# Slots of two tiles and 2 MB transfers in a streaming covariance-attention kernel

## What was changed

A slot now holds two neighbouring tiles (a group) of one channel block, and the ring has 12 such slots in the same memory. A load or a store moves a whole slot, 128 rows of 16 KB, except that the last group of each image is loaded tile by tile, and the first group of each image, and the last group of the last image, are stored tile by tile. A second set of semaphores counts the second tile of a slot where it travels alone. A refill waits for all stores of its slot; the lag of four blocks stays, but is one block in the first image. The computation is unchanged but for where in a slot it finds its columns.

```diff
     PAIR = 2 * CHUNK
     HALVES = TILE // PAIR
-    UNITS = TILES * KB
-    SLOTS = 24
+    GROUP = 2
+    GROUPS_M = TILES // GROUP
+    SLABS = GROUPS_M * KB
+    SLOTS = 12
     CYCLE = 3
-    LOADS_A_CYCLE = CYCLE * UNITS // SLOTS
+    LOADS_A_CYCLE = CYCLE * SLABS // SLOTS
     CYCLES = IMAGES // CYCLE
-    REFILLS = IMAGES * UNITS - SLOTS
     LOAD_LAG = 4
+    FIRST_LAG = 1
     LAG = 2
     LAST = TILES - 1
-    assert KB == 2 and HALVES == 2 and CYCLES * CYCLE == IMAGES - 1 and CYCLE * UNITS % SLOTS == 0
+    assert KB == 2 and HALVES == 2 and CYCLES * CYCLE == IMAGES - 1 and CYCLE * SLABS % SLOTS == 0
...
         return (k + r) % HALVES
     def slot(image, n, k):
-        return (image[1] * UNITS + n * KB + k) % SLOTS
+        return (image[1] * SLABS + n // GROUP * KB + k) % SLOTS
+    def columns(n, part, size):
+        return bass.ts(n % GROUP * (TILE // size) + part, size)
     def marks(image, n, k):
-        return image[0] * (16 * LOADS_A_CYCLE) + 16 * ((image[1] * UNITS + n * KB + k) // SLOTS + 1)
-    def unit(u):
-        i, rest = divmod(u, UNITS)
-        return (i // CYCLE, i % CYCLE), rest // KB, rest % KB
+        return image[0] * (16 * LOADS_A_CYCLE) + 16 * ((image[1] * SLABS + n // GROUP * KB + k) // SLOTS + 1)
+    def second_marks(image):
+        return 16 * (image[0] + image[1] // CYCLE + 1)
+    def whole(g):
+        return [(GROUP * g, GROUP, k) for k in range(KB)]
+    def by_tile(g):
+        return [(n, 1, k) for n in range(GROUP * g, GROUP * (g + 1)) for k in range(KB)]
+    def blocks_stored(slab):
+        i, rest = divmod(slab, SLABS)
+        g, k = divmod(rest, KB)
+        return (i * TILES + g * GROUP) * KB + (GROUP * KB - KB + k + 1 if g == 0 else GROUP * (k + 1))
     SOFTMAX_SCALE = 1.0 / (M * float(IC) ** 0.5)
...
             return ctx.enter_context(nc.semaphore(name))
-        ring = sb("ring", [P, SLOTS, TILE])
+        ring = sb("ring", [P, SLOTS, GROUP * TILE])
         y_sb = sb("y_sb", [P, 2, CHUNK])
         t_sb = sb("t_sb", [P, CHUNK])
         GROUPS = CHUNK // P
...
         ps_v = ps_s[:, 256:256 + C]
         x_loaded = [sem(f"x_loaded{s}") for s in range(SLOTS)]
+        x_loaded_second = [sem(f"x_loaded_second{s}") for s in range(SLOTS)]
         stored = [sem(f"stored{s}") for s in range(SLOTS)]
+        stored_second = [sem(f"stored_second{s}") for s in range(SLOTS)]
         weights_loaded = sem("weights_loaded")
         zeroed = sem("zeroed")
         ident_ready = sem("ident_ready")
...
         def spare(n):
-            return (IMAGES * UNITS + n) % SLOTS
+            return (IMAGES * SLABS + n // GROUP) % SLOTS
         def shift_of(image, n, r):
-            return ring[:, spare(n), bass.ts(r, PAIR)] if is_last(image) else shift[:]
+            return ring[:, spare(n), columns(n, r, PAIR)] if is_last(image) else shift[:]
         block = ctx.enter_context(nc.Block())
         @block.sync
         def _(sp):
-            def load(u):
-                image, n, k = unit(u)
+            given = [[0, 0] for _ in range(SLOTS)]
+            def load(image, n, tiles, k):
                 s = slot(image, n, k)
-                sp.dma_start(ring[:, s], x_blocks[number(image), :, k, bass.ts(n, TILE)]).then_inc(x_loaded[s], 16)
-            def store(u):
-                image, n, k = unit(u)
+                part = ring[:, s, n % GROUP * TILE:(n % GROUP + tiles) * TILE]
+                loaded = x_loaded_second if n % GROUP else x_loaded
+                sp.dma_start(part, x_blocks[number(image), :, k, n * TILE:(n + tiles) * TILE])\
+                    .then_inc(loaded[s], 16)
+            def store(image, n, tiles, k):
                 s = slot(image, n, k)
+                last = n + tiles - 1
                 if k == 0:
-                    sp.wait_ge(out_added, FREE + dve_blocks(image, n) + ROUNDS)
+                    sp.wait_ge(out_added, FREE + dve_blocks(image, last) + ROUNDS)
                 else:
-                    sp.wait_ge(shift_added, FREE + act_blocks(image, n) + len(act_rounds(image)))
+                    sp.wait_ge(shift_added, FREE + act_blocks(image, last) + len(act_rounds(image)))
                     if not is_last(image):
-                        sp.wait_ge(out_added, FREE + dve_blocks(image, n) + DVE_BLOCKS)
-                sp.dma_start(out_blocks[number(image), :, k, bass.ts(n, TILE)], ring[:, s]).then_inc(stored[s], 16)
-            def refill(u):
-                image, n, k = unit(u)
-                sp.wait_ge(stored[slot(image, n, k)], marks(image, n, k))
-                load(u + SLOTS)
-            for u in range(SLOTS):
-                load(u)
-            refilled = 0
-            for u in range(IMAGES * UNITS):
-                store(u)
-                catch_up = u % UNITS == UNITS - 1 or u == REFILLS - 1
-                free = u + 1 if catch_up else u + 1 - LOAD_LAG
-                while refilled < min(free, REFILLS):
-                    refill(refilled)
-                    refilled += 1
+                        sp.wait_ge(out_added, FREE + dve_blocks(image, last) + DVE_BLOCKS)
+                part = ring[:, s, n % GROUP * TILE:(n % GROUP + tiles) * TILE]
+                given[s][n % GROUP] += 16
+                sp.dma_start(out_blocks[number(image), :, k, n * TILE:(n + tiles) * TILE], part)\
+                    .then_inc((stored_second if n % GROUP else stored)[s], 16)
+            def loads_of(g):
+                return by_tile(g) if g == GROUPS_M - 1 else whole(g)
+            def stores_of(image, g):
+                return by_tile(g) if g == 0 or is_last(image) and g == GROUPS_M - 1 else whole(g)
+            def refill(slab):
+                i, rest = divmod(slab, SLABS)
+                g, k = divmod(rest, KB)
+                image = divmod(i, CYCLE)
+                s = slot(image, GROUP * g, k)
+                sp.wait_ge(stored[s], given[s][0])
+                if given[s][1]:
+                    sp.wait_ge(stored_second[s], given[s][1])
+                for n, tiles, of in loads_of(g):
+                    if of == k and n % GROUP == 0 or k == KB - 1 and n % GROUP:
+                        load(image, n, tiles, of)
+            for g in range(GROUPS_M):
+                for n, tiles, k in loads_of(g):
+                    load((0, 0), n, tiles, k)
+            for g in range(SLOTS // KB - GROUPS_M):
+                for n, tiles, k in loads_of(g):
+                    load((0, 1), n, tiles, k)
+            slab = SLOTS
+            blocks = 0
+            for i in range(IMAGES):
+                image = divmod(i, CYCLE)
+                for g in range(GROUPS_M):
+                    for n, tiles, k in stores_of(image, g):
+                        store(image, n, tiles, k)
+                        blocks += tiles
+                        catch_up = blocks in (KB * TILES * (i + 1), blocks_stored(IMAGES * SLABS - 1 - SLOTS))
+                        lag = 0 if catch_up else FIRST_LAG if i == 0 else LOAD_LAG
+                        while slab < IMAGES * SLABS and blocks_stored(slab - SLOTS) + lag <= blocks:
+                            refill(slab)
+                            slab += 1
             for s in range(SLOTS):
-                sp.wait_ge(stored[s], 16 * ((IMAGES * UNITS - 1 - s) // SLOTS + 1))
+                sp.wait_ge(stored[s], given[s][0])
+                if given[s][1]:
+                    sp.wait_ge(stored_second[s], given[s][1])
         @block.gpsimd
         def _(pool):
...
             def add_shift(image):
                 for n in range(TILES):
                     for r in act_rounds(image):
-                        block_x = ring[:, slot(image, n, 1), bass.ts(half_of(1, r), PAIR)]
+                        block_x = ring[:, slot(image, n, 1), columns(n, half_of(1, r), PAIR)]
                         pool.wait_ge(wy_copied, FREE + act_blocks(image, n) + r + 1)
                         pool.tensor_tensor(block_x, block_x, shift_of(image, n, r), ALU.add).then_inc(shift_added, 1)
...
         @block.tensor
         def _(pe):
             def chunk(image, n, k, q):
-                return ring[:, slot(image, n, k), bass.ts(q, CHUNK)]
+                return ring[:, slot(image, n, k), columns(n, q, CHUNK)]
             def theta(image, n):
                 if not (n == 0 and is_first(image)):
                     pe.wait_ge(t_copied, tiles(image, n))
                 for k in range(KB):
-                    pe.wait_ge(x_loaded[slot(image, n, k)], marks(image, n, k))
+                    if n // GROUP == GROUPS_M - 1 and n % GROUP:
+                        pe.wait_ge(x_loaded_second[slot(image, n, k)], second_marks(image))
+                    else:
+                        pe.wait_ge(x_loaded[slot(image, n, k)], marks(image, n, k))
                     for q in range(QUADS):
                         mm = pe.matmul(ps_t[q * IC:(q + 1) * IC, :], theta_sb[:, k, :], chunk(image, n, k, q),
                                        start=(k == 0), stop=(k == KB - 1))
...
```

(4 more changed lines are left out.)

## What the kernel has to compute

```python
xf = x.reshape(b, c, m)
g_x = einsum('ic,bcm->bim', g_w, xf) + g_b[None, :, None]
t = einsum('ic,bcm->bim', theta_w, xf) + theta_b[None, :, None]
mu = mean(t, axis=-1)
sigma = einsum('bim,bjm->bij', t, t) / m - mu[:, :, None] * mu[:, None, :]
attn = softmax(sigma / sqrt(ic), axis=-1)
y = einsum('bij,bjm->bim', attn, g_x)
w_y = einsum('ci,bim->bcm', w_w, y) + w_b[None, :, None]
return (w_y + xf).reshape(b, c, h, w)
```

## Baseline

| | |
|---|---|
| Time, median of 3 runs | 1298.92 us (1297.34 to 1301.91) |
| The profiled execution: time, and its span | 1300.55 us, 1298.6 us |
| Granted TensorE clock, mean | 0.95 |
| Busy: PE, DVE, ACT, POOL | 79%, 44%, 26%, 25% of the span |
| DMA: data queue's share of 16 engines' span | 99.7% |
| DMA: moved, mean rate | 538.20 MB, 414 GB/s |
| Loads of x | 256 of 1024.0 KB, 20.0 us from issue to landing |
| Stores | 256 of 1024.0 KB, 18.6 us from issue to landing |

### Profiler output for the unedited kernel

How to read it: one execution, slowest core, us unless ns; L and a number is a source line. 1 busy time by engine, 2 the same in 40 slices (tenths; PEclk the granted TensorE clock), 3 DMA queues, 4 the chain that set the end, 5 groups by cost and what they waited for, 6 DMA issues and landing times.

```text
span 1298.6 us, 18620 instructions
## 1 busy us (share of the span) xinstructions
PE 1026.0 (79%) x7392; PEld 341.6 (26%) x7392; DVE 573.6 (44%) x603; ACT 343.7 (26%) x458; POOL 321.9 (25%) x143
## 2 busy tenths in 40 slices
PE   5897978859888696787968859788796787968884
PEld 1223222322322222222222212222222222222221
DVE  1253644516455253353535515455253353535533
ACT  1232322213232131232313213232231232312243
POOL 0031322303222031221312203222031221312247
PEclk9899998989999899899999979999899899999998
DMA  9999999999999999999999999999999999999988
GB/s 391 422 384 426 425 426 426 425 426 422 426 426 426 426 398 426 412 405 426 426 426 409 404 426 397 426 410 407 426 386 426 414 404 425 426 426 419 408 372 370
DMA packets 73996, 538.20 MB, mean 414 GB/s; under 512 B 8224, under 2 KB 8384, under 8 KB 8384
## 3 DMA queue, kind: packets, MB, share of 16 engines
q1 hardware_dynamic: 73728, 536.90, 99.7%
q10 hardware_dynamic: 192, 0.13, 0.0%
HBM read 268.57 MB, written 268.44 MB: 414 GB/s over the span
## 4 chain that ended last, share of the span: by engine, by line
issue 59%; POOL 17%; DMA 11%; PE 8%; DVE 3%; ACT 1%; POOLq 0%; SPq 0%; DVEq 0%; ACTq 0%
POOL ring L242 17%; DMA out_dram<-ring 6%; DMA ring<-in_x_dram 5%; PE ps_out L303 4%; DVE ring L446 3%; PE ps_t L261 2%; PE ps_y L278 1%; PE ps_s L268 1%; ACT t_sb L367 1%; DVE tT L437 0%; POOLq L241 0%; PE ps_s L316 0%; POOLq L111 0%; PE ps_s L310 0%; ACT t_sb L389 0%
## 5 line engine op out<-in xcount | busy, mean ns | idle before, releaser
L446 DVE SCALAR_TENSOR_TENSOR ring<-ps_out,weights_sb,ring 128x1024 f32<-128x1024 f32 x376 | 468.7, 1273 | 269.8 <-PE ps_out L303 268.6
L242 POOL TENSOR_TENSOR ring<-ring,shift 128x1024 f32<-128x1024 f32 x120 | 282.5, 2354 | 944.4 <-ACT shift L382 944.4
L303 PE MATMUL ps_out<-y_sb,v_sb 32*128 32x512 f32 x2048 | 349.5, 666 | 129.2 <-DVE ring L446 95.5
L261 PE MATMUL ps_t<-ring,weights_sb 128*32 128x512 f32 x2048 | 261.9, 620 | 81.2 <-DMA ring<-in_x_dram 73.5
L278 PE MATMUL ps_y<-ring,weights_sb 128*32 128x512 f32 x2048 | 289.8, 645 | 0.0
L437 DVE STREAM_TRANSPOSE tT<-t_sb 128x512 f32<-128x512 f32 x128 | 91.2, 713 | 396.9 <-ACT t_sb L367 370.6
L367 ACT ACTIVATE t_sb<-ps_t,weights_sb 128x512 f32<-128x512 f32 x128 | 88.0, 687 | 455.3 <-PE ps_t L261 455.3
L303 PEld LDWEIGHTS ps_out<-y_sb,v_sb 32*128 32x128 f32 x2048 | 102.5, 190 | 376.5 <-DVE ring L446 290.9
L268 PE MATMUL ps_s<-tT 128*128 128x129 f32 x1024 | 152.8, 293 | 29.9 <-DVE tT L437 29.9
L382 ACT ACTIVATE shift<-ps_out,weights_sb 128x1024 f32<-128x1024 f32 x120 | 133.7, 1114 | 128.1 <-PE ps_out L303 128.1
L268 PEld LDWEIGHTS ps_s<-tT 128*128 128x128 f32 x1024 | 128.1, 196 | 145.3 <-issue 73.3
(11 more groups left out here) (24 smaller groups left out, 44.8 us busy)
## 6 DMA issues: line engine op xcount, KB each, us to landing
ring<-in_x_dram SPq DMA_DIRECT2D x256, 1024.0 KB, 20.0
out_dram<-ring SPq DMA_DIRECT2D x256, 1024.0 KB, 18.6
weights_sb<-in_weights_dram ACTq DMA_DIRECT2D x1, 98.0 KB, 5.3
w_sb<-in_w_wT_dram ACTq DMA_DIRECT2D x1, 32.0 KB, 5.7
```

The lines of the kernel that those rows point to most:

```text
L242: pool.tensor_tensor(block_x, block_x, shift_of(image, n, r), ALU.add).then_inc(shift_added, 1)
L261: mm = pe.matmul(ps_t[q * IC:(q + 1) * IC, :], theta_sb[:, k, :], chunk(image, n, k, q), start=(k == 0), stop=(k == KB - 1))
L303: mm = pe.matmul(ps_out[:, k, c, :], v_sb[rows, bass.ts(k, P)], y_sb[rows, n % 2, :], start=True, stop=True)
L446: dve.scalar_tensor_tensor(out=block_x, in0=ps_out[:, k, :, :], scalar=w_bias[:, k:k + 1], in1=block_x, op0=ALU.add, op1=ALU.add).then_inc ...
```

## On the chip

Slower: a run takes 1.1% more time than it did.

The changed kernel takes 1313.38 us (median of 4 runs, 1312.85 to 1314.57) against 1298.13 us for the kernel before beside it: a ratio of 1.0112, 95% interval 1.009 to 1.0133, so 15 us slower. The profiled executions have a span of 1298.6 us before and 1311.0 us after.

A forecast was written before the change was run, and what follows sets the result against it. The prediction took the DMA queue to bound the kernel. From 1,299 us it subtracted 9 for the saving and added 2 for coarser grain, giving 1,292 us, range 1,280 to 1,306.

The forecast's parts named there:

- a saving of 9 us: DMA queue: 192 transfers fewer, each with an assumed fixed cost, give 5 to 14 us; 9 us entered the sum.
- a charge of 2 us for the coarser grain: Turns between images: middle stores wait for both tiles and refills for 2 MB to land; charged 2 us.
- a cushion of five loads, some 12 us: Turn between images: at most five queued loads of 2.46 us, some 12 us, cover the 2.7 us until the first stores.
- The computing tail stays: Last stage, paced by GpSimd and the other engines at 356 GB/s: its some 8 us of lost time remain.
- 1 to 3% of a transfer is fixed: Each 1 MB transfer of 2.46 us: an assumed 25 to 75 ns is fixed, giving 5 to 14 us saved.
- The prediction's other estimate: DMA transfers: by the skill's 435.2 GB/s ceiling, 52 ns of each are overhead, and the sum would be 10 us.
- The way to the other side: Turns: 2 MB lumps thin the queue, one microsecond more lost at each of 15, nothing saved, about 1,314 us; slower 0.18.
- The count of 320 transfers: Whole kernel: 10 loads and 10 stores an image in place of 16 and 16, so 320 transfers instead of 512.

## Afterwards

### Why the prediction was wrong

The prediction was 1,292 us, faster, from a saving of 9 us and a charge of 2 us for the coarser grain; measured were 1313.38 us, 15 us slower.

**The charge for coarse grain failed; it is the main cause.** The prediction held that a cushion of five loads, some 12 us, covers the turn from one image to the next, and charged 2 us in all; measured, the grain and order cost some 20 us. It read SyncE's issues of the kernel before at 780 us, a turn after a jump, but only to the first stores (2.85 us after the loads, not 2.7), and not what comes behind them in the changed kernel: the two 2 MB stores of tiles 2 and 3, which wait for tile 3, and the next image's first load, which SyncE can only issue after them. Where TensorE also starts 5.6 to 6.1 us late, after the jump back of its loop, the queue empties: its share fell to 0.56 from 312 to 320 us and to 0.10 from 1044 to 1048 us. The four images after a jump took 83.7 us on average in place of 79.5, 17 us together. Both halves of the cause of these slow images are shown by removing each alone: with every store issued tile by tile, and the jumps left, they took 80.6 us, and the kernel 1306.29 us; with TensorE's loop written out, and the 2 MB stores left, 80.1 us, and the kernel 1306.64 us. With the new order kept but every 2 MB transfer issued as two of 1 MB in rows of 8 KB, they took 84.9 us and the kernel 1318.43 us: the loss belongs to the order and its waits, some 20 us against the kernel before, and not to long rows.

With the next image's first loads issued ahead of the 2 MB stores the four images came down as well, to 79.8 us, but the eight others rose to 82.3, since these loads wait for stores to land and hold up what stands behind them; that kernel took 1323.31 us.

Each of the first two removals gave back only some 7 of the 15 us, and no run makes both. Of the 8 us that are left, most lie in the start (the third image's attention ended 5.5 us later than in the kernel before with the loop written out, 9.4 us later with all stores by tile) and in the last image (8.9 and 4.4 us longer). Why the start grew is open. The granted TensorE clock fell with the change, from 0.950 to 0.932. It was not what the removals gave back, since with the loop written out it was 0.926 and with all stores by tile 0.931; whether it has a part in the 8 us that are left, no run tells.

**"The computing tail stays" held for the computing alone.** From the last image's attention to the end of GpSimd's last addition it was 44.7 us before and 44.9 after. But the stores still under way behind it took 9.4 us more, in place of 7.0, so that the whole part grew from 51.8 to 54.3 us. There are no loads left to fill the queue, and the 2 MB stores leave holes, a share of 0.50 from 1270 to 1280 us, where the kernel before has 0.99 to 1.01 from 1260 to 1280 us:

```profile
1260.00:1270.00 10.00, 8.32 (x68) 1.75 (x62) 5.14 (x4) 5.62 (x6) 9.24 (x5) 1.00 0.71 292
1270.00:1280.00 10.00, 8.43 (x64) 1.82 (x64) 5.08 (x4) 5.62 (x6) 9.25 (x4) 1.00 0.50 209
```

GpSimd's last addition, before and after:

```profile
1289.22 2.34 POOL L242 TENSOR_TENSOR ring<-ring 128x1024 f32<-128x1024 f32 x1 [0.17 <-ACT ring L382]
...
1299.26 2.34 POOL L294 TENSOR_TENSOR ring<-ring 128x1024 f32<-128x1024 f32 x1 [1.12 <-ACT ring L437]
```

With all stores by tile the part took 50.4 us (45.0 of computing, and 5.4). And the last image's covariance part before it grew from 72.5 to 77.4 us, since tile 4 waits for loads of 2 MB; with all loads by tile it took 72.4 us. These 7.4 us were nowhere in the sum.

**The saving was put too high.** The sum had 9 us for 192 fewer transfers and longer rows; it measured about 5 us, the difference of the ratios 1.0154 and 1.0112 of two kernels with the same order of issues, one with rows of 8 KB in 512 transfers and one mostly with rows of 16 KB in 322 (TensorE and ScalarE also wait for two signals in the first where one does in the second). Their intervals just overlap, so the size is rough. The step "1 to 3% of a transfer is fixed" was an assumption that no row bore; 5 us over 190 transfers is some 26 ns each, its low end. None of it lies in the eight images away from a jump, 636.8 us in both, and most in the four images after a jump, 334.9 us against 339.8. The prediction's other estimate, from the ceiling that the Trainium skill gives (DMA: Bandwidth & Descriptors, "Where 436 GB/s comes from"), was 52 ns a transfer and 10 us in all, twice what the runs show.

**The way to the other side was named, with the right total and the wrong spread.** The prediction's rival was one microsecond at each of 15 turns and nothing saved, 1,314 us. The total fits by luck; in truth four turns lost 4.3 us each, the eight other images gained 1.8 us each, the start lost 2.6 and the last image 7.4 us, and the longer rows did save something. That gain of 14.7 us is there with short rows too (79.6 us in both), so it comes with the new order and not with the rows. How, was not tried: the kernel before has slow stretches at full share around the turns (335 and 339 GB/s), and what makes a busy queue slow there stays open.

**What held.** The DMA queue does bound the kernel: where its share fell, the images grew longer, and where it was filled again they came back. The count of 320 transfers was right but for two (the page has 96 + 94 of 2 MB and 64 + 68 of 1 MB, in all 322, since the last image stores two more).

### What to carry to other kernels

A transfer that gathers two tiles leaves when the later one is ready, and on a queue that one engine issues in order everything behind it waits too: before making stores coarser, look at what stands behind them where the queue is least full, not at the mean fill. A cushion must be read at the worst turn, here one after a loop's jump, and to the first load behind the stores; list the longest waits of every turn. When the grain of loads, of stores and the row length change together, price each alone: here rows and transfer size gave 5 us, and the grain took some 20.

### What was not expected of the hardware

- Rows of 16 KB in transfers of 2 MB ran at 427 to 431 GB/s in the 14 fullest slices of the span, rows of 8 KB at 425 to 427 in the same order of issues: about 1%.
- A loop of TensorE over a long body cost 5.6 to 6.1 us of issue at each jump back, and 0.5 us at most once written out. In the kernel before the queue stayed full behind the first of those waits (share 1.01 from 304 to 320 us), and the four images after a jump took 79.5 us, less than the 81.4 us of the others; only with the coarse stores did they become longer than the others. What the loop costs the kernel before was not tried.
- The DMA share tells two kinds of low rate apart: 335 GB/s at a share of 0.97, and 232 GB/s at 0.56. Only the second is a queue that had run empty, here behind stores that waited; what makes a busy queue slow is open.
